# More constant products in TensorE's waits, and a bias product moved, in the last five layers of a gated cross-attention stack

## The chip, the cores and the metric

One core of a Trainium2 chip runs the whole program. The metric is the device time of one execution in microseconds (us): 343.19 us, the median of 3 runs (343.12 to 343.77).

## What is computed

The reference is a stack of four blocks on x, two batch elements of 512 rows by 128. Each block adds a gated cross-attention with 77 context rows per batch element and then a gated feed-forward layer; each of the eight layers begins with a layer norm.

```python
x = x + tanh(g_xattn[0]) * L0_xattn(layernorm(x), ctx)      # L0x
x = x + tanh(g_ffn[0])   * L0_ffn(layernorm(x))             # L0f: 8 experts, top 2
x = x + tanh(g_xattn[1]) * L1_xattn(layernorm(x), ctx)      # L1x: 16 heads
x = x + tanh(g_ffn[1])   * L1_ffn(layernorm(x))             # L1f: quantised
x = x + tanh(g_xattn[2]) * L2_xattn(layernorm(x), ctx)      # L2x: 16 heads, masked
x = x + tanh(g_ffn[2])   * L2_ffn(layernorm(x))             # L2f: ternary, gated
x = x + tanh(g_xattn[3]) * L3_xattn(layernorm(x), ctx)      # L3x: one head
x = x + tanh(g_ffn[3])   * L3_ffn(layernorm(x))             # L3f: best of 8 experts
```

The change touches L1f to L3f. The quantised layer L1f divides its whole input by one scale, rounds, multiplies, adds a bias, applies gelu, and does the same once more; each scale comes from the largest magnitude of a whole tensor:

```python
def quant(x):
    scale = maximum(max(abs(x)), 1e-6) / 127
    return round(x / scale), scale
def qlinear(x, w, b):
    xq, sx = quant(x); wq, sw = quant(w)
    return (xq @ wq.T + b) * (sw * sx)
h = gelu(qlinear(x, w1, b1)); out = qlinear(h, w2, b2)
```

## The kernel before

x stays in the core's memory as 8 tiles of 128 rows, four per batch element. Five engines each have their own instruction stream, written by hand in order, and meet by semaphores; there is no scheduler. What one engine's stream lists next waits for everything ahead of it on that engine.

PSUM's eight banks are split into three rings: `S` (four banks, products that are read soon), `TR` (two, transposes) and `O` (two, outputs). A ring hands its banks out in a fixed order of names, and `acquire(ring, name)` makes TensorE wait until the bank's last reader is done.

**The constant products.** `idle_work(bank, n)` (L997) issues n products of two constant tiles, 128x512 bf16, into a bank that the next real product overwrites. Nothing reads their result. The kernel has such blocks already in most layers, the last five among them; their matmul is L1000.

**L1f.** `m3_and_v3` does small products for a later layer. `total_max(0)` waits for the per-partition maximum, transposes it (L959), and after VectorE has reduced it spreads it to all partitions (L965). VectorE and ScalarE round the normed rows, TensorE transposes them (L972) and does eight up products (L1357), each read by ScalarE's gelu and then by VectorE's maximum (L1855). `total_max(1)` is the same for the second scale. Then the second bias goes into both `O` banks as a product of one row of ones with the bias (L1363, one partition), and the down products (L1372) are added on top, as VectorE finishes each quarter of the rounded hidden rows. VectorE's update (L1876) adds the result to x.

**L2x.** `transpose_rows` (L953), ScalarE's copy, `queries` (L1293), another copy, then for each of 8 tiles the scores of 16 heads in three pieces (L1255 and the mask's L1257), VectorE's maximum and subtraction (L1798, L1799), ScalarE's exponential, VectorE's sum, POOL's division, transposes (L980) and the weighted values (L1278).

**L2f.** Rows are rounded and transposed (L972), `gate_up` (L1382) makes two products per tile, ScalarE's silu and VectorE's product (L1893) follow, POOL and ScalarE round, `rounded_transposes` (L1392) and `down_2` (L1400) finish.

**L3x and L3f.** One-head attention (L1423 scores, L1439, L1431), read by VectorE (L1954). In L3f `rows_times_root` (L1460) forms the mean row, `pick` (L1467) the expert's scores, VectorE chooses (L1990) and copies that expert's weights; then for each batch element four up products (`up_3`, L1474) and the down products (`down_3`, L1484).

Of the kernel before, what the change touches and what calls it, by code (L numbers as in the profile page):

```python
# [25 lines left out]
TB = SEQ // P  # L26
T = B * TB
# [142 lines left out]
def program(nc, a, out):  # L170
    ctx = ExitStack()
    with ctx:
# [79 lines left out]
        lnT = sb("lnT", [P, T, P])  # L252
# [34 lines left out]
        xqT = sb("xqT", [P, T * P], BF16)  # L287
# [652 lines left out]
        def _(pe):  # L940
            def acquire(ring_, key):
                if ring_.reused(key):
                    pe.wait_ge(*ring_.freed_before(key))
                return ring_.bank(key)

            def transpose_rows(layer, b):

                key = ("lnT", layer, b)
                bank = acquire(TR, key)
                rows = x if layer in SCORED else ln  # L950
                pe.wait_ge(*(x_done(layer, b) if layer in SCORED else ln_done(layer, b)))
                for t in range(TB):
                    ins = pe.transpose(bank[:, t * P:t * P + P], rows[:, b * TB + t, :], ident[:, :])  # L953
                ins.then_inc(TR.full(key), 1)
# [42 lines left out]
            def idle_work(bank, n):  # L997

                for _ in range(n):
                    pe.matmul(bank[:, :].rearrange("p (c k) -> p c k", c=C), identb[:, :],  # L1000
                              onesb[:, :].unsqueeze(1).to_broadcast([P, C, P]), start=True, stop=True)
# [244 lines left out]
            def attention(layer):  # L1246
# [43 lines left out]
                def queries(b):  # L1290
                    bank = acquire(S, ("q2", b))
                    pe.wait_ge(*lnT_done("L2x", b))
                    pe.matmul(bank[:, :], w2x[:, 0, :], lnTf[:, b * SEQ:b * SEQ + SEQ],  # L1293
                              start=True, stop=True).then_inc(S.full(("q2", b)), 1)
# [6 lines left out]
                            transpose_chunks(("v2", bb, j), v2T[bb], c0, c1, ident)  # L1301

                if layer == "L2x":
                    transpose_rows("L2x", 0)
                    pe.wait_ge(*S.freed(("all", "w")))
                    queries(0)
                    pe.wait_ge(pen_ready, 1)
                    pe.wait_ge(*S.freed(("q2", 0)))
                else:
                    pe.wait_ge(*lnT_done("L1x", 0))  # L1310
# [33 lines left out]
                spread(i, hall[0:1, i:i + 1]).then_inc(S.full(("all", i)), 1)  # L1344

            m3_and_v3()
            idle_work(acquire(S, ("maxT", 0)), 8)
            total_max(0)
            idle_work(acquire(TR, ("xqT", "L1f", 0)), 5)
            for b in range(B):  # L1350
# [2 lines left out]
            for b in range(B):  # L1353
                pe.wait_ge(*TR.freed(("xqT", "L1f", b)))
                for c in range(C):
                    bank = acquire(S, ("h1", b, c))
                    pe.matmul(bank[:, :], fw1q[:, c * P:c * P + P], xqT[:, b * SEQ:b * SEQ + SEQ],  # L1357
                              start=True, stop=True).then_inc(S.full(("h1", b, c)), 1)
            idle_work(acquire(S, ("maxT", 1)), 7)
            total_max(1)  # L1360
            idle_work(acquire(O, ("L1f", 0)), 4)
            for b in range(B):
                pe.matmul(acquire(O, ("L1f", b))[:, :].rearrange("p (t d) -> p t d", t=TB), ones[0:1, :],  # L1363
                          b2_1[0:1, :].unsqueeze(1).to_broadcast([1, TB, D]), start=True, stop=False)
            for b in range(B):
                bank = O.bank(("L1f", b))
                for t in range(TB):
                    n = b * TB + t
                    if t % 2 == 0:
                        pe.wait_ge(hq_ready, n // 2 + 1)  # L1370
                    for c in range(C):
                        ins = pe.matmul(bank[:, t * D:t * D + D], hqb[:, c, n * P:n * P + P], fw2q[:, c, :],  # L1372
                                        start=False, stop=t == TB - 1 and c == C - 1)
                ins.then_inc(O.full(("L1f", b)), 1)
# [28 lines left out]
                    ins.then_inc(O.full(key), 1)  # L1403

            transpose_quantised("L2f", 0)
            gate_up(0)
            gate_up(1)
            gate_up(2)
            gate_up(3)
            transpose_quantised("L2f", 1)  # L1410
            for n in range(TB, T + 5):
                if n < T:
                    gate_up(n)
                if n - TB < T:
                    rounded_transposes(n - TB)
                if n > TB:
                    down_2(n - TB - 1)

            def scores_3(b):
                bank = acquire(S, ("s3", b))  # L1420
# [19 lines left out]
                ins.then_inc(TR.full(("aT3", b)), 1)  # L1440

            transpose_rows("L3x", 0)
            idle_work(acquire(TR, ("lnT", "L3x", 1)), 2)
            scores_3(0)
            transpose_rows("L3x", 1)
            idle_work(acquire(TR, ("aT3", 0)), 2)
            scores_3(1)
            idle_work(acquire(TR, ("aT3", 0)), 1)
            probabilities_3(0)
            idle_work(acquire(O, ("L3x", 0)), 1)  # L1450
            attention_out_3(0)
            probabilities_3(1)
            idle_work(acquire(O, ("L3x", 1)), 1)
            attention_out_3(1)

            def rows_times_root():
# [29 lines left out]
                ins.then_inc(O.full(("L3f", b, i)), 1)  # L1486

            pe.wait_ge(*loaded("l3f"))
            idle_work(acquire(S, "rows3"), 3)
            rows_times_root()  # L1490
            transpose_rows("L3f", 0)
            pick(0)
            idle_work(acquire(S, ("h3", 0, 0)), 4)
            for c in range(C):
                up_3(0, c)
            transpose_rows("L3f", 1)
            down_3(0, 0)
            pick(1)
            down_3(0, 1)
            for c in range(C):  # L1500
                up_3(1, c)
            for i in range(2):
                down_3(1, i)

# [574 lines left out]
```

## Time and profile before

| | |
|---|---|
| median of 3 runs | 343.19 us |
| the profiled execution, its own time | 342.71 us |
| its span in the trace | 341.0 us |
| mean granted TensorE clock | 0.905 of full |
| TensorE matmul busy | 281.6 us, 83% of the span |
| VectorE busy | 209.7 us, 61% |
| ScalarE busy | 141.9 us, 42% |
| GpSimd busy | 122.1 us, 36% |

The profiled execution took 1.7 us more than its span, which is the time around the program's first and last instruction. Times in rows are counted from the span's start. PE is TensorE, DVE VectorE, ACT ScalarE, POOL GpSimd. A row of the timeline gives start, duration, engine, line, operation, what it writes and reads, and how many instructions were merged; the bracket is the engine's idle time just before, and the instruction whose end let it go on. A matmul's duration runs to its last result, so products that follow each other overlap a little.

### The profile page before, as it was taken

What the parts mean: (1) busy time and instruction counts of PE and PEld (TensorE: products, weight loads), DVE (VectorE), ACT (ScalarE), POOL (GpSimd) and SP (SyncE); (2) the same over time, 40 slices, a digit from 0 to 9 for tenths busy, and PEclk for the clock granted to TensorE, in tenths of its full rate; (3) what the DMA queues carried; (4) which work ended last, traced back from release to release, by engine and by line L of the source; (5) the groups of instructions that cost most, each with busy time, mean ns of one, the idle gap of its engine ahead of it and who ended that gap; (6) DMA issues with size and microseconds to landing.
All of it is one profiled execution on the core that took longest, in us unless ns stands there. A gap on an engine that the chain in (4) does not pass through costs nothing.

```text
span 341.0 us, 5283 instructions
## 1 busy us (share of the span) xinstructions
PE 281.6 (83%) x1874; PEld 207.4 (61%) x1876; DVE 209.7 (61%) x584; ACT 141.9 (42%) x271; POOL 122.1 (36%) x132
## 2 busy tenths in 40 slices
PE   4989966699969998786998966998799763787995
PEld 1559755599768995454888832634476642566364
DVE  3756896701101121899997457949799789778531
ACT  1220863343522324464556328204546744652231
POOL 6640317546655451234346010112825612321100
PEclk9997998789979999799999979569799995878599
DMA  6930126777657614029100010000000000000001
GB/s 188 371 133 1 62 72 222 205 259 246 198 165 206 217 38 140 0 58 394 42 2 2 22 39 2 0 0 0 2 0 3 2 0 0 3 0 1 0 9 55
DMA packets 17911, 28.63 MB, mean 84 GB/s; under 512 B 3632, under 2 KB 10494, under 8 KB 17886
## 3 DMA queue, kind: packets, MB, share of 16 engines
q1 hardware_dynamic: 15972, 25.12, 22.1%
q0 software_dynamic: 1536, 3.02, 3.7%
q10 hardware_dynamic: 378, 0.16, 0.3%
q8 instruction: 15, 0.25, 0.3%
q14 instruction: 10, 0.08, 0.1%
HBM read 25.21 MB, written 3.08 MB: 83 GB/s over the span
## 4 chain that ended last, share of the span: by engine, by line
PE 47%; DVE 27%; issue 8%; ACT 6%; POOL 4%; DMA 3%; another core or an unknown queue 3%; SPq 0%; DVEq 0%; ACTq 0%; POOLq 0%
PE bank L1205 6%; PE bank L1213 5%; DVE psums L1804 4%; DVE pmax L1798 4%; DVE pr L1799 4%; PE bank L1000 4%; PE bank L980 3%; PE bank L1253 3%; PE bank L1474 3%; PE bank L1270 3%; PE bank L1484 2%; DVE hmax L1855 2%; ACT pr L818 2%; PE bank L953 1%
## 5 line engine op out<-in xcount | busy, mean ns | idle before, releaser
L572 POOL TENSOR_TENSOR rstd<-var,minus_half 128x4 f32<-128x4 f32 x16 | 16.5, 1032 | 88.9 <-DVE var L1524 88.7
L597 POOL TENSOR_TENSOR pr<-pr,psums 128x1232 f32<-128x1232 f32 x12 | 27.0, 2250 | 40.6 <-DVE psums L1806 40.6
L1776 DVE COPY acc<-bank 128x128 f32<-128x128 f32 x23 | 6.7, 292 | 46.2 <-PE bank L1213 26.8
L648 POOL DMA_INDIRECT yt<-acc,back x23 | 22.6, 983 | 25.6 <-DVE acc L1776 22.9
L1798 DVE TENSOR_REDUCE pmax<-bank 128x6 f32<-128x462 f32 (+1 forms) x48 | 26.9, 561 | 7.2 <-PE bank L1257 6.2
L686 ACT ACTIVATE prT<-bank 128x512 f32<-128x512 f32 (+1 forms) x48 | 22.1, 486 | 21.8 <-PE bank L980 21.5
L635 POOL DMA_INDIRECT pr<-lnd,source x23 | 23.9, 1037 | 17.4 <-DVE source L1730 10.7
L980 PE MATMUL bank<-ident,pr 128*128 128x128 f32 (+1 forms) x140 | 22.4, 289 | 7.8 <-ACT prT L689 6.9
L790 ACT ACTIVATE prT<-bank 128x512 f32<-128x512 f32 x23 | 13.8, 598 | 36.2 <-PE bank L1205 22.5
L1205 PE MATMUL bank<-prT,experts 128*128 128x128 f32 x184 | 26.3, 287 | 1.2 <-issue 1.2
L1000 PE MATMUL bank<-onesb,identb 128*128 128x512 bf16 x81 | 25.4, 444 | 0.4 <-ACT hT L869 0.3
L818 ACT ACTIVATE pr<-pr,rstd 128x1232 f32<-128x1232 f32 x12 | 15.9, 1322 | 23.1 <-DVE pr L1799 22.9
L1213 PE MATMUL bank<-experts,prT 128*128 128x128 f32 x184 | 25.3, 285 | 0.0
L1213 PEld LDWEIGHTS bank<-experts,prT 128*128 128x128 f32 x184 | 24.1, 203 | 1.9 <-issue 1.7
L1205 PEld LDWEIGHTS bank<-prT,experts 128*128 128x128 f32 x184 | 23.8, 201 | 2.1 <-issue 2.1
L980 PEld LDWEIGHTS bank<-ident,pr 128*128 128x128 f32 (+1 forms) x140 | 16.8, 145 | 13.2 <-POOL pr L597 6.9
L1255 PE MATMUL bank<-k2blk,hq_prod 128*128 128x462 f32 (+1 forms) x48 | 22.8, 559 | 1.7 <-DVE pr L1799 1.0
L1799 DVE TENSOR_TENSOR pr<-bank,pmax 128x462 f32<-128x462 f32 (+1 forms) x36 | 21.1, 586 | 1.2
L1253 PE MATMUL bank<-m,lnT 128*128 128x462 f32 (+1 forms) x48 | 20.0, 554 | 1.3 <-ACT lnT L679 0.7
L1270 PE MATMUL bank<-n,prT 128*128 128x128 f32 (+1 forms) x160 | 19.3, 276 | 0.5 <-ACT prT L689 0.5
L1270 PEld LDWEIGHTS bank<-n,prT 128*128 128x128 f32 (+1 forms) x160 | 18.5, 192 | 0.8 <-ACT prT L689 0.8
L1804 DVE TENSOR_REDUCE psums<-pr 128x16 f32<-128x1232 f32 x12 | 17.1, 1428 | 0.3 <-ACT pr L818 0.3
(347 smaller groups left out, 570.6 us busy)
## 6 DMA issues: line engine op xcount, KB each, us to landing
experts<-in_w SPq DMA_DIRECT2D x23, 512.0 KB
experts<-in_w SPq DMA_DIRECT2D x2, 2048.0 KB
lnd<-ln SPq DMA_DIRECT2D x4, 256.0 KB, 2.9
experts<-yt SPq DMA_DIRECT2D x4, 256.0 KB, 4.0
x<-in_x SPq DMA_DIRECT2D x2, 256.0 KB, 3.7
wkv<-in_wk SPq DMA_DIRECT2D x1, 512.0 KB, 7.3
wkv<-in_wv SPq DMA_DIRECT2D x1, 512.0 KB, 5.8
wqT<-in_wqT SPq DMA_DIRECT2D x1, 512.0 KB, 6.4
```

Source lines behind the costliest of these rows:

```text
L597: pool.tensor_tensor(v, v, psums[:, n % 4, 1, :].unsqueeze(2).to_broadcast([P, H, R]), ALU.mult).then_inc(p_ready, 1)
L635: pool.indirect_dma_start(out=xs[:, j % NX, :], out_offset=None, in_=lnd, in_offset=bass.IndirectOffsetOnAxis(ap=source[:, j:j + 1], axis= ...
L980: ins = pe.transpose(bank[0:n, (c - c0) * P:(c - c0 + 1) * P], src[:, c * P:c * P + n], id_[:, :])
L1000: pe.matmul(bank[:, :].rearrange("p (c k) -> p c k", c=C), identb[:, :], onesb[:, :].unsqueeze(1).to_broadcast([P, C, P]), start=True, sto ...
L1205: ins = pe.matmul(bank[:, c * P:c * P + P], experts[:, j % NW, 0, c * P:c * P + P], xgT[:, j // 2 % 2, j % 2 * P:(j % 2 + 1) * P], start=T ...
L1213: ins = pe.matmul(bank[:, 0:D], hb[:, j % 3, c, :], experts[:, j % NW, 1, c * P:c * P + P], start=(c == 0), stop=(c == C - 1))
L1253: ins = pe.matmul(o, lnT[:, n, :], m1[:, n // TB, h0 * R:h1 * R], start=True, stop=True)
L1255: pe.matmul(o, q2T[:, n // TB, n % TB * P:(n % TB + 1) * P], k2blk[:, n // TB, h0:h1, :], start=True, stop=False)
L1270: ins = pe.matmul(o, prT[0:k, n % 2, c, :], n1[0:k, n // TB, c, :], start=(c == 0), stop=(c == CH - 1))
L1798: step(dve.tensor_reduce(pmax[:, n % 4, h0:h1], v, AX, ALU.max))
L1799: dve.tensor_tensor(pr4[n % 4][:, h0 * R:h1 * R].rearrange("p (h r) -> p h r", h=h1 - h0), v, bc(pmax[:, n % 4, h0:h1], R), ALU.subtract). ...
L1804: step(dve.tensor_reduce(psums[:, n % 4, 0, :], pr4[n % 4].rearrange("p (h r) -> p h r", h=H), AX, ALU.add))
```

## The change

72 more constant products stand in TensorE's stream, in blocks that grow or are new; each new block comes with the `acquire` of the bank it writes. In L1f the seven products between the last up product and `total_max(1)` are gone, two products follow each of the four up products of the second batch element, and the bias products come ahead of `total_max(1)` instead of behind it, with five constant products between. Nothing changes on the other engines or in the DMAs. The diff without its unchanged lines (`...` marks what is left out):

```diff
                 if layer == "L2x":
+                    idle_work(acquire(TR, ("lnT", "L2x", 0)), 4)
                     transpose_rows("L2x", 0)
                     pe.wait_ge(*S.freed(("all", "w")))
+                    idle_work(acquire(S, ("q2", 0)), 3)
                     queries(0)
                     pe.wait_ge(pen_ready, 1)
+                    idle_work(acquire(S, ("L2x", 0, 0)), 3)
                     pe.wait_ge(*S.freed(("q2", 0)))
...
             m3_and_v3()
-            idle_work(acquire(S, ("maxT", 0)), 8)
+            idle_work(acquire(S, ("maxT", 0)), 14)
             total_max(0)
...
                     pe.matmul(bank[:, :], fw1q[:, c * P:c * P + P], xqT[:, b * SEQ:b * SEQ + SEQ],
                               start=True, stop=True).then_inc(S.full(("h1", b, c)), 1)
-            idle_work(acquire(S, ("maxT", 1)), 7)
-            total_max(1)
-            idle_work(acquire(O, ("L1f", 0)), 4)
+                    if b == 1:
+                        idle_work(acquire(O, ("L1f", 0)), 2)
             for b in range(B):
                 pe.matmul(acquire(O, ("L1f", b))[:, :].rearrange("p (t d) -> p t d", t=TB), ones[0:1, :],
                           b2_1[0:1, :].unsqueeze(1).to_broadcast([1, TB, D]), start=True, stop=False)
+            idle_work(acquire(S, ("maxT", 1)), 5)
+            total_max(1)
+            idle_work(acquire(TR, ("lnT", "L2x", 0)), 8)
...
             transpose_quantised("L2f", 0)
+            idle_work(acquire(S, ("gate", 0)), 3)
             gate_up(0)
...
             gate_up(3)
+            idle_work(acquire(TR, ("xqT", "L2f", 1)), 15)
             transpose_quantised("L2f", 1)
+            idle_work(acquire(TR, ("guT", 0)), 3)
...
                     down_2(n - TB - 1)
+                if T <= n < T + 2:
+                    idle_work(acquire(TR, ("guT", n - TB + 1)), 3)
...
-            idle_work(acquire(TR, ("lnT", "L3x", 1)), 2)
+            idle_work(acquire(TR, ("lnT", "L3x", 1)), 3)
...
-            idle_work(acquire(TR, ("aT3", 0)), 1)
+            idle_work(acquire(TR, ("aT3", 0)), 2)
             probabilities_3(0)
-            idle_work(acquire(O, ("L3x", 0)), 1)
+            idle_work(acquire(O, ("L3x", 0)), 3)
...
-            idle_work(acquire(O, ("L3x", 1)), 1)
+            idle_work(acquire(O, ("L3x", 1)), 3)
...
-            idle_work(acquire(S, "rows3"), 3)
+            idle_work(acquire(S, "rows3"), 8)
             rows_times_root()
...
-            idle_work(acquire(S, ("h3", 0, 0)), 4)
+            idle_work(acquire(S, ("h3", 0, 0)), 7)
...
+            idle_work(acquire(TR, ("lnT", "L3f", 1)), 2)
             transpose_rows("L3f", 1)
...
+            idle_work(acquire(O, ("L3f", 1, 0)), 3)
             for i in range(2):
                 down_3(1, i)
```

TensorE's order in L1f, from the last up products to the down products, before (L1000 is a constant product, L1357 and after the change L1360 an up product, L959 and L965 the second maximum, L1363 and L1365 the bias, L1372 and L1377 the down products):

```order
L1357 MATMUL bank<-xqT,fw1q 128x512 x8
L1000 MATMUL bank<-onesb,identb 128x512 x7
L959 MATMUL bank<-ident,hmax 1x128
L965 MATMUL bank<-hall,ones 128x1
L1000 MATMUL bank<-onesb,identb 128x512 x4
L1363 MATMUL bank<-b_1,ones 128x512 x2
L1372 MATMUL bank<-fw2q,wkv 128x128 x32
```

The same place after the change, from the last of the eight up products on:

```order
L1360 MATMUL bank<-xqT,fw1q 128x512
L1000 MATMUL bank<-onesb,identb 128x512 x2
L1365 MATMUL bank<-b_1,ones 128x512 x2
L1000 MATMUL bank<-onesb,identb 128x512 x5
L959 MATMUL bank<-ident,hmax 1x128
L965 MATMUL bank<-hall,ones 128x1
L1000 MATMUL bank<-onesb,identb 128x512 x8
L1377 MATMUL bank<-fw2q,wkv 128x128 x32
```

The bias has moved ahead of the maximum, and eight constant products stand where four and the bias stood.

TensorE's order from L1f's last product into L2x, as a piece of the difference (L953 transposes the rows, L1293 is the query product, L1255 and L1257 the first scores):

```order
-L953 MATMUL bank<-ident,x 128x128 x4
+L953 MATMUL bank<-ident,x 128x128 x4
+L1000 MATMUL bank<-onesb,identb 128x512 x3
 L1293 MATMUL bank<-lnT,w2x 128x512
+L1000 MATMUL bank<-onesb,identb 128x512 x3
 L1255 MATMUL bank<-k2blk,hq_prod 128x462
 L1257 MATMUL bank<-penalty,identb 128x462
```

Three constant products now stand ahead of the query product and three ahead of the first scores; four more stand ahead of the transposes.

## Rows read from the trace of the kernel before

**Rows 1.** Page, part 4: the chain that ended last, by engine.

```profile
PE 47%; DVE 27%; issue 8%; ACT 6%; POOL 4%; DMA 3%; another core or an unknown queue 3%; SPq 0%; DVEq 0%; ACTq 0%; POOLq 0%
```

**Rows 2.** Stretches: length, busy PE, PEld, DVE, ACT, POOL, granted clock, DMA, GB/s.

```profile
201.00:204.40 3.40, 2.95 (x13) 1.53 (x13) 1.85 (x7) 1.65 (x3) 0.00 (x0) 0.50 0.00 0
...
211.20:214.60 3.40, 2.91 (x11) 1.34 (x11) 2.43 (x6) 2.43 (x3) 0.00 (x0) 1.00 0.00 0
214.60:228.30 13.70, 12.19 (x48) 6.84 (x47) 8.43 (x28) 1.42 (x3) 2.02 (x2) 0.50 0.00 0
...
242.00:245.30 3.30, 3.30 (x10) 1.93 (x9) 2.90 (x5) 1.42 (x3) 3.30 (x3) 0.50 0.02 5
245.40:282.90 37.50, 31.64 (x334) 21.11 (x334) 31.59 (x72) 21.99 (x42) 14.98 (x10) 1.00 0.00 1
283.00:293.10 10.10, 5.92 (x26) 4.15 (x27) 8.52 (x20) 5.73 (x10) 2.74 (x4) 0.50 0.00 0
...
300.00:303.40 3.40, 3.12 (x17) 2.02 (x15) 2.57 (x15) 2.56 (x4) 1.04 (x1) 0.50 0.00 0
303.40:313.60 10.20, 7.74 (x54) 5.51 (x53) 8.16 (x36) 2.70 (x5) 2.02 (x2) 1.00 0.00 1
313.70:323.80 10.10, 9.53 (x24) 4.62 (x24) 6.30 (x28) 2.14 (x4) 1.16 (x1) 0.50 0.00 0
```

**Rows 3.** Timeline of L1f, first maximum and transposes.

```profile
199.86 0.27 PE L959 MATMUL bank<-ident,hmax 128*1 128x128 f32 x1 [1.68 <-DVE hmax L1833]
...
200.87 2.23 PE L1000 MATMUL bank<-onesb,identb 128*128 128x512 bf16 x5
...
201.89 0.43 DVE L1847 TENSOR_SCALAR xqb<-wqT 128x512 bf16<-128x512 f32 x1
...
202.89 1.06 PE L972 MATMUL bank<-identb,xqb 128*128 128x128 bf16 x8
```

**Rows 4.** Timeline of L1f, second maximum, bias and update.

```profile
208.30 1.68 PE L1000 MATMUL bank<-onesb,identb 128*128 128x512 bf16 x7 [0.28 <-ACT hT L869]
...
211.23 0.27 PE L959 MATMUL bank<-ident,hmax 128*1 128x128 f32 x1 [1.24 <-DVE hmax L1858]
...
213.21 2.39 PE L1363 MATMUL bank<-b,ones 1*128 1x512 f32 x4
...
217.52 0.75 DVE L1876 SCALAR_TENSOR_TENSOR x<-bank,wsc,x 128x512 f32<-128x512 f32 x1 [0.52 <-PE bank L1372]
```

**Rows 5.** Timeline of L2x, transposes to scores, and its later wait.

```profile
218.91 1.06 PE L953 MATMUL bank<-ident,x 128*128 128x128 f32 x4
...
220.75 2.05 PE L1293 MATMUL bank<-lnT,w2x 128*128 128x512 f32 x2 [0.78 <-ACT lnT L679]
...
225.83 0.64 DVE L1798 TENSOR_REDUCE pmax<-bank 128x6 f32<-128x462 f32 x1 [3.86 <-PE bank L1257]
...
227.76 0.64 DVE L1798 TENSOR_REDUCE pmax<-bank 128x6 f32<-128x462 f32 x1 [0.61 <-PE bank L1257]
...
246.68 0.64 DVE L1798 TENSOR_REDUCE pmax<-bank 128x6 f32<-128x462 f32 x1 [1.71 <-PE bank L1257]
```

**Rows 6.** Timeline of L2f, three waits.

```profile
286.49 0.59 PE L972 MATMUL bank<-identb,xqb 128*128 128x128 bf16 x4 [4.44 <-DVE xqb L1919]
...
291.06 0.75 DVE L1893 SCALAR_TENSOR_TENSOR pr<-bank,tsc,prT 128x512 f32<-128x512 f32 x1 [0.81 <-ACT prT L882]
...
295.02 0.75 DVE L1893 SCALAR_TENSOR_TENSOR pr<-bank,tsc,prT 128x512 f32<-128x512 f32 x1 [0.86 <-ACT prT L882]
```

**Rows 7.** Timeline of L3x and L3f.

```profile
304.27 0.91 DVE L1954 SCALAR_TENSOR_TENSOR att_all<-bank,rstd,cb_rows 128x77 f32<-128x77 f32 x4 [0.44 <-PE bank L1423]
...
313.37 1.59 PE L1460 MATMUL bank<-rstd,x 128*128 128x1 f32 x8 [0.84 <-POOL rstd L572]
...
316.18 0.15 DVE L1990 SCALAR_TENSOR_TENSOR sc<-bank,br 1x8 f32<-1x8 f32 x1 [0.70 <-PE bank L1467]
...
318.43 6.38 PE L1474 MATMUL bank<-lnT,hq_prod 128*128 128x512 f32 x8 [0.57 <-issue]
...
324.64 0.60 PE L953 MATMUL bank<-ident,ln 128*128 128x128 f32 x4
...
329.89 3.67 PE L1474 MATMUL bank<-lnT,hq_prod 128*128 128x512 f32 x8
```

## The prediction

> **What bounds the kernel now.** I read the page first, for the chain that ended last [rows 1]: nearly half of it is TensorE (47%), a quarter VectorE (27%). No engine is the bound throughout; the two hand the work back and forth, so what one instruction of the chain gains reaches the end if its successor is waiting for it.
>
> Then I cut the last 140 us into stretches of one clock level [rows 2]. TensorE's granted clock is a share of 2.4 GHz, and every such stretch is at 1.00 or at 0.50, that is 2.4 or 1.2 GHz. Six stretches are at 0.50: 3.4 + 13.7 + 3.3 + 10.1 + 3.4 + 10.1 = 44.0 us, and in the two long ones that matter most (214.6 to 228.3 and 313.7 to 323.8) TensorE is busy 12.2 of 13.7 and 9.5 of 10.1 us. So these five layers run their products at half speed for almost a third of their time. What TensorE did before a fall: it stood idle for 1.68 us up to 199.86 ahead of the fall at 201.0, for 1.24 us up to 211.23 ahead of the one at 214.6, and from 282.05 on (286.49 - 4.44) ahead of the one at 283 [rows 3, 4, 6]. The row of 211.2 to 214.6 warns that busy is not enough: TensorE was busy 2.91 of 3.4 us there and the clock fell at the end; most of it was the bias product, which uses one partition (1x512, 2.39 us) [rows 4].
>
> Last, the timeline for the waits of the others on TensorE in those stretches; they price what comes back [rows 3 to 7].
>
> **What a constant product costs.** One is 128x512 bf16: 7 took 1.68 us at full clock, 0.24 each [rows 4]; 5 took 2.23 at half, 0.45 each [rows 3]. The change adds 72 of them. It issues no DMA and moves nothing on POOL's, SP's, ACT's or VectorE's streams. A block costs nothing where it ends before TensorE's next input; past that, TensorE's whole queue slips behind it.
>
> **The sum, in the order of the program.**
>
> 1. First maximum. The block ahead grows from 8 to 14: 6 x 0.24 = 1.44 us in an idle time of 1.68 [rows 3], no overrun. With the clock up, the next 5 products take 1.2 instead of 2.23 us and end at 202.1, before the rounded rows are there (201.89 + 0.43 = 202.32), so the transposes start at 202.37 and not at 202.89: 0.5. They take 1.06 us at half clock, and ScalarE waits for the first four: 0.2 more. **0.7** (bounds 0.5 and 0.8).
>
> 2. The bias. Now it stands behind the second maximum and VectorE's update waits 0.52 us for the down product behind it [rows 4]. Moved ahead, it lies in the wait for the maximum: **0.5**, since VectorE's own rounding is next late (bounds 0.3 and 0.52). The price: four passes of 512, at 3.67/8 = 0.46 us each [rows 7], 1.84 us, plus the same 7 constant products (1.68). The up products end at 208.30 - 0.28 = 208.02, and 208.02 + 3.52 = 211.54 against 211.23, when the maximum's transpose starts now. **-0.1** (0 to -0.3; successive products overlap their ends, so I take the low side). Everything in this stretch moves with the up products, so the margin is the same after step 1. The eight products behind the maximum are hidden by VectorE's rounding: the maximum's steps take about 1.0 us (199.86 to 200.87 the first time [rows 3]), so even at half clock they end at 211.23 + 1.0 + 3.6 = 215.8, and VectorE can't update before 217.52 - 0.52 = 217.0.
>
> 3. To the first scores of the next attention. From the updated rows (217.52 + 0.75 = 218.27) to VectorE's first score maximum (225.83) it takes 7.6 us, of which VectorE waits 3.86 [rows 5], all at half clock. The transposes start 0.64 us late, behind the down product; four constant products will still stand there, I take 0.3 of it back. Transposes: 1.06 to 0.60 (the same at full clock [rows 7]), 0.46. The query product: 2.05 to 2 x 0.46 + 0.1 = 1.0, 1.05. The first head (two passes and a bf16 product): at half about 2.05 + 0.45, at full 2 x 0.46 + 0.24 = 1.16; scaled by 462/512, 1.1 less. Then VectorE's second wait of 0.61 goes, because a head then takes TensorE less than VectorE's two instructions of 0.64. 0.3 + 0.46 + 1.05 + 1.1 + 0.61 = **3.5** (2.9 to 4.1). From there VectorE is the bound and keeps the lead.
>
> 4. In that attention VectorE waits once more, 1.71 us at 246.68, for scores that were late in the half-clock stretch of 242.0 to 245.3 [rows 2, 5]. No product is added there. Whether the clock falls again, 3.5 us earlier in the program, the rows cannot say; bounds 0 and 1.7, I take the middle, **0.9**.
>
> 5. The ternary layer. Fifteen products fill a wait of 4.44 us [rows 6]: 3.6 us at full clock, no overrun. VectorE's waits of 0.81 and 0.86 for ScalarE, which itself waited for products at half clock, go: **1.7** (1.2 to 1.9, the upper end with the last products at full clock). The groups of three lie in waits for ScalarE's copies and for POOL; without that cover each would cost its 0.7 us.
>
> 6. The third attention: VectorE's wait of 0.44 [rows 7]. The new products fill its gaps and may run a little past the next input; I take **0.3** of it (0 to 0.44).
>
> 7. The last layer. Three products and an idle time of 0.84 us precede the mean product at 313.37; 5 more need 1.2: an overrun of at most 0.36, **-0.2**. With the clock up, the pick comes earlier, until VectorE (which waited 0.70 for it) is late itself: **0.65** (0.4 to 0.7). The up product of the first batch element takes 6.38 us at half clock and 3.67 at full, the same eight passes of the second [rows 7]: **2.7** (2.2 to 2.9).
>
> Sum: 0.7 + 0.5 - 0.1 + 3.5 + 0.9 + 1.7 + 0.3 - 0.2 + 0.65 + 2.7 = 10.65 us. The profiled execution took 342.71 us; that gives 332.1. The median of the runs is 343.19, 0.5 above it, and 343.19 - 10.65 = **332.5 us** is the forecast.
>
> The waits that `acquire` puts ahead of a block are for banks read long before. The one to check is the bank of the last layer's first output, ahead of the last three products: VectorE frees it during the up product, and the next real product waits for it anyway.
>
> **A rule against this sum.** TensorE is busy for only 5.92 of 10.1 us in the half-clock stretch at 283, and VectorE 8.52 [rows 2]; so part of the 44.0 us costs nothing now. The Trainium skill, page "TensorE: Matmul & The Clock Gate", section "Terms", puts the penalty at the whole throttled time multiplied by one minus the clock's share; by it the sum would be 22 us.
>
> **The rivals.**
> - *The clock falls in one or two stretches all the same.* The weakest place is the one with the bias: after the change, TensorE has there 1.8 us of one-partition work, five products and the maximum's two small ones, and the row of 211.2 to 214.6 shows such a mix ending in a fall. If the clock then stays down to the scores, step 3 is lost: 332.5 + 3.5 = 336.0. If it falls where the second attention ends, with nothing added, half speed on about 2 us of transposes and products there: 334.5. For it: that row. Against: eight full products follow directly. 334 to 336.5.
> - *The fill overruns; slower.* If the clock is at 1.2 GHz when a block is entered and the block does not lift it, a product costs 0.45: fifteen take 6.75 us against 4.44 idle (2.3 late), and eight before the mean product 3.6 against 0.81 + 0.84 (1.95 late). With no gain elsewhere, 343.19 + 4.25 = 347.4. It decides as soon as these two entries are at half clock. Against: the clock is 1.00 from 245.4 to 282.9 and from 303.4 to 313.6, so both are entered at full clock [rows 2].
> - *The clock rises and the time does not*, because others are late anyway: 343.2. For it: VectorE's 27% of the chain. Against: its waits of 3.86, 0.61, 1.71, 0.81, 0.86 and 0.70 us are for TensorE or what TensorE held up.
> - *All half-clock time is path*: every stretch at 1.2 GHz shrinks to half, 44.0/2 = 22 us, 321.2. Against: TensorE idles 4.44 us in one of them and waits for VectorE there [rows 6].
>
> **How the numbers follow.** Forecast 0.66, partial fall 0.27, overrun 0.03, no change 0.02, all of it 0.02. The upper bounds of the steps add up to 13 us (330.2), the lower ones to 6.6 (336.6), which takes in the partial falls. Range 330.3 to 337.0. A measurement can tell about 0.2% of this kernel from no change, 0.7 us: faster 0.66 + 0.27 + 0.02 = 0.95, same 0.02, slower 0.03.
>
> **What would show it.** Right: clock 1.00 from the second maximum to the scores and through the last layer; the first up product of the last layer near 3.7 us; VectorE's first score maximum some 4.6 us earlier; no wait of 0.81 and 0.86 in the ternary layer. Wrong: a fall right after the second maximum that lasts to the scores; a constant product still running when its next real product has its input; more than 0.4 us lost at the maximum or before the mean product. A time above 337 would say that the fill does not hold the clock.

## The result

The changed kernel took 334.35 us (median of 10 runs, 332.27 to 337.49), the kernel before, timed beside it, 343.15 (10 runs, 337.52 to 347.40). The ratio is 0.9861, with an interval of 0.9801 to 0.9921; like every ratio below it leaves out runs more than 1.5% above the fastest of their kernel, and of the widely scattered runs before that leaves the two best, so it sets the change against 338.9 us. The medians are 8.8 us apart, a ratio of 0.974. In the course of the study, which used several chips, the kernel before ran 86 times (333.3 to 347.4, mean 341.6, standard deviation 3.1) and the changed one 22 times (332.3 to 339.3, mean 334.6, 1.8). The means differ by 7.0 us, give or take 1.0 (95%, from these deviations): a ratio of 0.9795. The forecast was 332.5 us and a gain of 10.65.

The page of the changed kernel, the chain that ended last, by engine:

```profile
PE 51%; DVE 25%; issue 9%; ACT 6%; POOL 4%; DMA 3%; SPq 0%; DVEq 0%; POOLq 0%; ACTq 0%; another core or an unknown queue 0%
```

The stretches of one clock level from the first product of the small set ahead of L1f to the end (columns as in [rows 2]):

```profile
195.40:212.40 17.00, 14.69 (x71) 6.53 (x71) 11.91 (x34) 9.87 (x17) 1.18 (x2) 1.00 0.10 32
212.50:215.80 3.30, 3.08 (x9) 1.44 (x10) 2.46 (x6) 2.10 (x1) 0.00 (x0) 0.50 0.00 0
215.90:232.90 17.00, 14.97 (x81) 7.93 (x79) 15.17 (x40) 3.18 (x4) 4.26 (x3) 1.00 0.00 0
233.00:236.30 3.30, 3.30 (x10) 2.09 (x9) 3.23 (x6) 1.64 (x3) 0.00 (x0) 0.50 0.00 0
236.40:331.20 94.80, 81.32 (x638) 52.93 (x638) 72.23 (x205) 47.83 (x85) 29.98 (x25) 1.00 0.02 7
```

Two stretches at 0.50 (1.2 GHz), 6.6 us in all, stand where 44.0 us stood [rows 2], and none after 236.3. The share of TensorE in the chain rose from 47% to 51%; the constant products themselves make up 4% of the chain before and 6% after.

The timeline of the changed kernel, the rows that answer to [rows 3 to 7]:

```profile
197.61 3.20 PE L1000 MATMUL bank<-onesb,identb 128*128 128x512 bf16 x14
201.19 0.27 PE L959 MATMUL bank<-ident,hmax 128*1 128x128 f32 x1 [0.39 <-DVE hmax L1845]
202.20 1.25 PE L1000 MATMUL bank<-onesb,identb 128*128 128x512 bf16 x5
203.79 0.72 PE L972 MATMUL bank<-identb,xqb 128*128 128x128 bf16 x8 [0.34 <-DVE xqb L1859]
208.98 1.98 PE L1365 MATMUL bank<-b,ones 1*128 1x512 f32 x4
210.90 1.25 PE L1000 MATMUL bank<-onesb,identb 128*128 128x512 bf16 x5
211.99 0.27 PE L959 MATMUL bank<-ident,hmax 128*1 128x128 f32 x1
213.21 3.19 PE L1000 MATMUL bank<-onesb,identb 128*128 128x512 bf16 x8
218.00 0.75 DVE L1888 SCALAR_TENSOR_TENSOR x<-bank,wsc,x 128x512 f32<-128x512 f32 x1
219.16 0.60 PE L953 MATMUL bank<-ident,x 128*128 128x128 f32 x4
220.54 1.10 PE L1293 MATMUL bank<-lnT,w2x 128*128 128x512 f32 x2
223.60 0.64 DVE L1810 TENSOR_REDUCE pmax<-bank 128x6 f32<-128x462 f32 x1 [1.14 <-PE bank L1257]
242.57 0.64 DVE L1810 TENSOR_REDUCE pmax<-bank 128x6 f32<-128x462 f32 x1 [0.53 <-PE bank L1257]
282.37 0.38 PE L972 MATMUL bank<-identb,xqb 128*128 128x128 bf16 x4 [1.20 <-DVE xqb L1931]
305.29 1.89 PE L1000 MATMUL bank<-onesb,identb 128*128 128x512 bf16 x8
305.79 1.01 POOL L572 TENSOR_TENSOR rstd<-var,minus_half 128x4 f32<-128x4 f32 x1 [7.05 <-DVE var L1536]
307.02 0.95 PE L1470 MATMUL bank<-rstd,x 128*128 128x1 f32 x8
311.34 3.67 PE L1484 MATMUL bank<-lnT,hq_prod 128*128 128x512 f32 x8 [0.81 <-issue]
320.09 3.67 PE L1484 MATMUL bank<-lnT,hq_prod 128*128 128x512 f32 x8
```

Five constant products at 202.20 take 1.25 us where they took 2.23 [rows 3]; the query product takes 1.10 instead of 2.05 and VectorE's first score wait is 1.14 instead of 3.86 [rows 5]; the wait before the ternary layer's second transposes still has 1.20 us left [rows 6]; the last layer's first up product takes 3.67 instead of 6.38 [rows 7]. The eight products at 213.21 took 3.19 us: the clock fell at 212.5, during the second maximum, after the bias on one partition.

These two profiled executions bear the sum out as a whole. From the first product of the small set (`bank<-k3T,w3x`, at 194.11 before and 195.43 after) to the end they take 146.9 and 135.8 us, 11.1 apart. The runs, though, do not differ by that much: 7.0 us in the means. The experiments are about this difference.

### The profile page after: what moved, and what is told of

It reads as the page before. It is cut to its first block, busy times and chain, and to the rows that moved or that the text cites. A ratio compares the mean times of both kernels' runs of the same rounds, so it can differ in the third digit from the quotient of the medians.

```text
span 331.2 us, 5428 instructions
## 1 busy us (share of the span) xinstructions
PE 285.3 (86%) x1945; PEld 209.5 (63%) x1948; DVE 207.7 (63%) x584; ACT 141.6 (43%) x271; POOL 122.7 (37%) x132
## 4 chain that ended last, share of the span: by engine, by line
PE 51%; DVE 25%; issue 9%; ACT 6%; POOL 4%; DMA 3%; SPq 0%; DVEq 0%; POOLq 0%; ACTq 0%; another core or an unknown queue 0%
PE bank L1205 8%; PE bank L1000 6%; PE bank L1213 6%; DVE pmax L1810 4%; DVE psums L1816 4%; DVE pr L1811 4%; PE bank L1253 3%; PE bank L980 3%; PE bank L1270 3%; PE bank L1494 2%; PE bank L1484 2%; ACT pr L818 2%; PE bank L1180 1%; DMA experts<-yt 1%; DMA pr<-lnd,source 1%
## 5 line engine op out<-in xcount | busy, mean ns | idle before, releaser
L1000 PE MATMUL bank<-onesb,identb 128*128 128x512 bf16 x153 | 42.0, 404 | 0.1
L1205 PE MATMUL bank<-prT,experts 128*128 128x128 f32 x184 | 28.3, 302 | 1.3 <-issue 1.3
L1205 PEld LDWEIGHTS bank<-prT,experts 128*128 128x128 f32 x184 | 25.7, 215 | 2.0 <-issue 2.0
L1000 PEld LDWEIGHTS bank<-onesb,identb 128*128 128x128 bf16 x153 | 15.0, 104 | 16.3 <-issue 6.4
L1255 PE MATMUL bank<-k2blk,hq_prod 128*128 128x462 f32 (+1 forms) x48 | 21.8, 537 | 1.9 <-DVE pr L1811 1.6
L1253 PE MATMUL bank<-m,lnT 128*128 128x462 f32 (+1 forms) x48 | 20.8, 570 | 1.7 <-DVE pr L1811 1.0
```

The costliest lines, as they stand in the source:

```text
L1205: ins = pe.matmul(bank[:, c * P:c * P + P], experts[:, j % NW, 0, c * P:c * P + P], xgT[:, j // 2 % 2, j % 2 * P:(j % 2 + 1) * P], start=T ...
L1253: ins = pe.matmul(o, lnT[:, n, :], m1[:, n // TB, h0 * R:h1 * R], start=True, stop=True)
```

## The experiments

**How they are read.** Beside the times, each profile is cut in two at marks that every version has: the *early part* from the product `bank<-k3T,w3x` to the first score maximum of L2x's fifth tile (246.68 in [rows 5]), which holds steps 1 to 4 of the prediction, and the *late part* from there to the end, steps 5 to 7. What lies ahead of the first mark is the same code in all versions but e9. "Low" is the time at 1.2 GHz in that part. All in us. The runs of e1 to e4, of e5 to e8 and of e9 to e12 were taken on three chips, each set with runs of the kernel before beside it; the last column gives the median of those, and a median is best compared with the one in its own row.

| kernel | first mark at | early part, low | late part, low | runs: median (lowest to highest, count) | before beside it |
|---|---|---|---|---|---|
| before, first profile | 194.11 | 52.6, 20.5 | 94.3, 23.9 | 343.15 (337.52 to 347.40, 10) | – |
| before, second (e1) | 196.33 | 47.5, 10.2 | 93.4, 17.1 | 341.22 (337.04 to 344.95, 6) | 341.49 |
| before, third (e11) | 199.65 | 50.4, 13.7 | 94.0, 20.6 | 341.04 (337.79 to 345.80, 13) | 339.30 |
| early fill only (e2) | 197.25 | 46.9, 0 | 94.0, 20.6 | 337.30 (332.37 to 340.07, 6) | 341.49 |
| late fill only (e3) | 195.61 | 50.7, 13.6 | 89.8, 3.5 | 335.79 (331.81 to 337.92, 6) | 341.49 |
| bias moved only (e4) | 194.91 | 47.4, 6.8 | 93.1, 17.3 | 342.33 (337.13 to 344.42, 6) | 341.49 |
| no fill in the last five layers (e7) | 194.96 | 49.2, 17.1 | 95.0, 27.3 | 345.73 (340.83 to 348.92, 6) | 342.21 |
| the change | 195.43 | 47.1, 6.8 | 88.6, 0 | 334.35 (332.27 to 337.49, 10) | 343.15 |
| the change, second (e5) | 200.26 | 47.0, 3.4 | 88.6, 0 | 334.67 (332.33 to 339.27, 12) | 342.21 |
| bias over 128 partitions (e6) | 195.72 | 47.9, 3.4 | 89.8, 3.4 | 333.85 (331.45 to 337.38, 12) | 342.21 |
| two blocks doubled (e8) | 195.10 | 47.1, 6.8 | 91.7, 0 | 336.70 (335.39 to 340.45, 12) | 342.21 |
| bias moved back (e10) | 197.03 | 50.1, 6.8 | 88.6, 0 | 337.17 (330.54 to 340.36, 6) | 339.30 |
| ternary layer unfilled (e12) | 195.55 | 46.9, 0 | 90.7, 10.5 | 335.50 (331.37 to 338.54, 8) | 339.30 |
| more fill (e9) | 193.57 | 46.7, 0 | 88.6, 0 | 330.34 (328.57 to 333.54, 6) | 339.30 |

**e1_before_again and e11_before_third: the kernel before, drawn again.** No edit.

> The kernel before, unchanged, profiled and timed once more. Theory 1 (the half-clock stretches belong to the kernel; what scatters is the three layers ahead): from the first product for the later layer (bank<-k3T,w3x) to the end 146.9 us again, within 1, with the clock low over the same work as in the first profile. Theory 2 (the first profile was one draw: where the clock falls differs from execution to execution): the low stretches lie elsewhere, and that part takes between 141 and 150 us; the ratio of the two sets of runs of one kernel is 1.00, but with an interval of about half a per cent or more.

> The kernel before, a third draw. From the product bank<-k3T,w3x to the fifth tile's first score maximum the first two profiles took 52.6 and 47.5 us, and from there to the end 94.3 and 93.4. Theory 2: the first part again anywhere between 47 and 53, the second within 93 to 95. Theory 1: 52.6 was the rule and 47.5 the exception: 51 to 53.

The ratios of this kernel to itself were 1.001 (0.9891 to 1.0128) and 1.0131 (1.0034 to 1.0229): two sets of runs of one kernel can differ by over 1% here. The stretches of e1, from the first mark on:

```profile
196.30:204.00 7.70, 5.57 (x32) 3.04 (x31) 5.14 (x20) 1.45 (x5) 1.18 (x2) 1.00 0.19 68
204.10:210.90 6.80, 6.05 (x20) 1.90 (x19) 4.47 (x10) 5.60 (x10) 0.00 (x0) 0.50 0.01 2
...
217.80:221.10 3.30, 3.17 (x27) 2.75 (x24) 3.16 (x14) 0.10 (x1) 0.00 (x0) 0.50 0.00 0
221.20:282.50 61.30, 47.75 (x396) 29.61 (x396) 53.32 (x119) 31.84 (x57) 26.64 (x19) 1.00 0.00 1
282.70:289.40 6.70, 5.13 (x22) 3.48 (x23) 5.71 (x13) 3.24 (x5) 1.36 (x2) 0.50 0.00 0
...
310.00:320.10 10.10, 9.53 (x23) 4.62 (x23) 6.23 (x28) 2.14 (x4) 1.16 (x1) 0.50 0.00 0
```

and its timeline:

```profile
196.33 0.43 PE L1096 MATMUL bank<-k3T,w3x 128*128 128x154 f32 x2
...
219.90 1.06 PE L953 MATMUL bank<-ident,x 128*128 128x128 f32 x4
221.74 1.10 PE L1293 MATMUL bank<-lnT,w2x 128*128 128x512 f32 x2 [0.78 <-ACT lnT L679]
...
224.82 0.64 DVE L1798 TENSOR_REDUCE pmax<-bank 128x6 f32<-128x462 f32 x1 [1.46 <-PE bank L1257]
...
243.79 0.64 DVE L1798 TENSOR_REDUCE pmax<-bank 128x6 f32<-128x462 f32 x1 [0.54 <-PE bank L1257]
```

The same instructions as in [rows 5], and yet the clock is up again before the query product, which takes 1.10 us and not 2.05; VectorE waits 1.46 and not 3.86 for its first scores and 0.54 and not 1.71 for the fifth tile's. The long low stretch of 214.6 to 228.3 [rows 2] is not in this execution. In the third (e11) it is 10 us long and begins some 2.5 us earlier, counted from the first mark, so it lies over the bias and the down products and ends before the query product (the stretch, then rows of the timeline):

```profile
217.80:227.80 10.00, 9.46 (x44) 5.40 (x42) 7.15 (x20) 2.60 (x2) 0.57 (x1) 0.50 0.00 0
...
219.11 3.78 PE L1363 MATMUL bank<-b,ones 1*128 1x512 f32 x4
224.81 0.75 DVE L1876 SCALAR_TENSOR_TENSOR x<-bank,wsc,x 128x512 f32<-128x512 f32 x1 [2.61 <-PE bank L1372]
228.04 1.10 PE L1293 MATMUL bank<-lnT,w2x 128*128 128x512 f32 x2 [0.78 <-ACT lnT L679]
231.12 0.64 DVE L1798 TENSOR_REDUCE pmax<-bank 128x6 f32<-128x462 f32 x1 [1.86 <-PE bank L1257]
```

There VectorE waits 2.61 us for the update and not 0.52 [rows 4], and 1.86 for the scores and not 3.86. So theory 1 fell: the early part of the kernel before takes 52.6, 47.5 or 50.4 us, by where the clock falls. The late part hardly moves, 93.4 to 94.3, and the last layer's first up product ran at half clock in all three (6.38 us in [rows 7]; here e1, then e11):

```profile
314.62 6.44 PE L1474 MATMUL bank<-lnT,hq_prod 128*128 128x512 f32 x8 [0.57 <-issue]
321.62 6.28 PE L1474 MATMUL bank<-lnT,hq_prod 128*128 128x512 f32 x8 [0.58 <-issue]
```

**e5_after_again: the changed kernel, drawn again.** No edit.

> The changed kernel once more. Theory 2 (where the clock falls differs between executions, and the change takes most falls out of the last five layers): the part from the product bank<-k3T,w3x to the end takes 135.8 us again, within 1.5 (the kernel before gave 146.9 and 140.9 in two profiles), the runs scatter by less than half as much as those of before, median 334 to 335 against 341 to 343. Theory 1 (a fixed gain of 10.65): median 10 to 11 us below that of before.

Early and late part came out as in the first profile within 0.1 us. The median held and lies 7.5 us below the one beside it; the ratio is 0.993 (0.988 to 0.9979) where the first was 0.9861, as the 29 runs beside it reach down to 334.6 us. The scatter (a deviation of 1.8 us over both sets, against 3.1) shrank, though by less than the half that was expected. In these two profiles what is left lies ahead of the first mark, which the same code reached at 195.4 in the one and at 200.3 in the other.

**e2_first and e3_late: half of the change each.** In e2 the diff's lines for L1f and L2x alone, in e3 those from L2f on alone.

> Only the part of the change in the quantised layer and ahead of the second attention's first scores, the bias product's move included; the later layers as before. Theory 1: the steps 1 to 4 of the prediction, 5.5 us of the 11.1 that the two profiles differ by in the last five layers: about 337.6 against 343.2, ratio 0.984. Theory 2: the gain depends on how far the clock would have fallen there, 2 to 6 us, ratio 0.983 to 0.994, with wide scatter left by the unfilled later layers.

> Only the blocks of the ternary layer, the third attention and the last layer; the quantised layer as before. Theory 1: the steps 5 to 7, 5.1 to 5.6 us: about 337.8 against 343.2, ratio 0.984; the first up product of the last layer 3.7 us. Theory 2: 2 to 6 us, as some executions of the kernel before do not run those layers at half clock. If e2 and e3 add up to the whole change, the parts do not depend on each other.

The ratios were 0.9869 (0.9745 to 0.9994) and 0.9887 (0.9769 to 1.0006). In the profiles the parts do not depend on each other: e2 has the early part of the changed kernel (46.9) and the late part of the one before (94.0), e3 an early part like that of before (50.7) and a late part of 89.8, which is 1.2 above the changed kernel's 88.6, with one fall in the second attention (270.3 to 273.7). The times agree with that as far as their scatter lets them: 337.3 and 335.8 against 341.5 beside them.

**e4_bias_only and e10_bias_back: the bias alone.** e4 moves the bias ahead of the maximum in the kernel before:

```diff
+            for b in range(B):
+                pe.matmul(acquire(O, ("L1f", b))[:, :].rearrange("p (t d) -> p t d", t=TB), ones[0:1, :],
+                          b2_1[0:1, :].unsqueeze(1).to_broadcast([1, TB, D]), start=True, stop=False)
             idle_work(acquire(S, ("maxT", 1)), 7)
             total_max(1)
-            idle_work(acquire(O, ("L1f", 0)), 4)
-            for b in range(B):
-                pe.matmul(acquire(O, ("L1f", b))[:, :].rearrange("p (t d) -> p t d", t=TB), ones[0:1, :],
-                          b2_1[0:1, :].unsqueeze(1).to_broadcast([1, TB, D]), start=True, stop=False)
+            idle_work(acquire(TR, ("lnT", "L2x", 0)), 4)
```

e10 takes the changed kernel and puts these three lines behind the block of eight again.

> Only the bias product's move ahead of the second maximum; the blocks keep the sizes that they have in the kernel before. Theory 1 (step 2): VectorE's wait of 0.52 goes and little else, 0.3 to 0.5 us, ratio 0.999. Theory 2: the same, lost in the scatter. A rival of both: the bias, on one partition, now follows the up products in a stretch without much else, and the clock falls there earlier: 1 to 3 us slower.

> The changed kernel with the bias product behind the second maximum and its eight constant products, as the kernel before has it; every block keeps its size. Step 2: VectorE's update waits for the down product again, 0.5 us slower than the changed kernel; as 8 products and 1.9 us of bias now follow the maximum, 1 us at most. If the move does nothing, the same.

e4: ratio 1.0054 (0.9899 to 1.0208), early part 47.4 against 47.5 in the comparable draw e1; the move alone is not to be seen in the times. e10: 0.9785 (0.9722 to 0.9848), a median of 337.2 from runs of 330.5 to 340.4, 2.1 below the one beside it. Its early part takes 50.1, 2.9 more than that of the change, and two waits of VectorE stand out in it:

```profile
220.98 0.75 DVE L1888 SCALAR_TENSOR_TENSOR x<-bank,wsc,x 128x512 f32<-128x512 f32 x1 [1.80 <-PE bank L1377]
...
247.09 0.64 DVE L1810 TENSOR_REDUCE pmax<-bank 128x6 f32<-128x462 f32 x1 [1.75 <-PE bank L1257]
```

The clock had fallen at 214.9, over the constant products and the bias behind the maximum, and the update waits 1.80 us for them, which puts it 1.4 us later than in the change. The second wait, 1.2 us above the change's 0.53, comes from a fall at 242.2 in the second attention, where the change added nothing. Over all profiles with the bias behind the maximum the update waited 0.52, 2.61, 1.23, 0.86 and 1.80 us (before, e11, e3, e7, e10) and once not at all (e1); in the eight with the bias ahead of it no profile shows such a wait. What the move alone is worth in the time of the whole kernel stays open.

**e6_bias_wide: the bias over all partitions.**

```diff
-                pe.matmul(acquire(O, ("L1f", b))[:, :].rearrange("p (t d) -> p t d", t=TB), ones[0:1, :],
-                          b2_1[0:1, :].unsqueeze(1).to_broadcast([1, TB, D]), start=True, stop=False)
+                pe.matmul(acquire(O, ("L1f", b))[:, :].rearrange("p (t d) -> p t d", t=TB), ident[:, :],
+                          b2_1[:, :].unsqueeze(1).to_broadcast([P, TB, D]), start=True, stop=False)
```

> The changed kernel with the bias product written over all 128 partitions (identity times the bias that every partition holds) instead of one: the same four passes of 512 columns. If the thin bias product is why the clock still fell at the second maximum in the profile after (at 212.5), it does not fall there now, and the runs are 0.3 to 1 us faster, as the eight products behind the maximum are hidden either way. If it is the wait's place in the program and not the product, the clock falls all the same and the time is that of the changed kernel.

```profile
209.17 1.88 PE L1365 MATMUL bank<-b,ident 128*128 128x512 f32 x4
...
195.70:240.10 44.40, 36.78 (x185) 18.90 (x185) 36.84 (x90) 19.51 (x29) 9.21 (x8) 1.00 0.03 13
```

The clock stayed at 2.4 GHz through the whole quantised layer and the first scores, with the four passes of the bias about as long (1.88 us, in the change 1.98); it fell twice in the second attention instead (at 240.2 and 267.5). With the thin bias moved ahead and the full early fill it fell behind the second maximum in three of five profiles (the change, e5, e8: at 212.5, 217.9 and 212.2, each time 17.1 to 17.6 us behind the first mark), and not in the two others (e2, e12). With the wide bias it fell there in neither of two (this one and e9). So neither theory is settled: the thin product does not always let the clock fall, and two profiles are too few to say that the wide one never does. The time does not tell them apart either: 333.85 against 334.67 beside it (ratio to the kernel before 0.9875, 0.9803 to 0.9947).

**e7_no_fill: no constant product from L1f on.** All `idle_work` lines of the last five layers left out.

> The kernel before without any constant product in the last five layers (11 blocks, 38 products gone). If the fill is what holds the clock, the last five layers run at half clock for longer still: 3 to 8 us slower than before, 345 to 350. If the blocks of before did little, as its runs scatter anyway, 340 to 344.

Ratio 1.0308 (1.0191 to 1.0426), 345.7 against 342.2. The blocks that the kernel had already were worth some 3.5 us in the medians. The profile, of the fastest of its six runs (340.83), shows only part of that: the late part is 1.1 longer than the mean of the three profiles of before (93.9), and the early part lies within their spread. In it the last layers run at half clock nearly from L3x to the second up product:

```profile
300.30:320.60 20.30, 15.27 (x59) 11.96 (x59) 12.95 (x59) 4.05 (x8) 3.18 (x3) 0.50 0.01 1
```

**e8_fill_double: two blocks that outlast their waits.**

```diff
-            idle_work(acquire(TR, ("xqT", "L2f", 1)), 15)
+            idle_work(acquire(TR, ("xqT", "L2f", 1)), 30)
...
-            idle_work(acquire(S, "rows3"), 8)
+            idle_work(acquire(S, "rows3"), 16)
```

> The changed kernel with two blocks doubled: 30 instead of 15 products ahead of the ternary layer's second transposes and 16 instead of 8 ahead of the mean product. At 0.22 us each and full clock, 15 more overrun a wait of 1.2 us left by 2.1 us, and 8 more cost 1.7: 3.8 us slower than the changed kernel, about 338. If the blocks ran at half clock, it would be twice that and more, 343 to 346. If TensorE were not on the path there, no difference.

```profile
277.43 6.64 PE L1000 MATMUL bank<-onesb,identb 128*128 128x512 bf16 x30
...
306.69 3.62 PE L1000 MATMUL bank<-onesb,identb 128*128 128x512 bf16 x16
```

The late part grew from 88.6 to 91.7, 3.1 us, the median by about 2 to 336.7 against 334.7 in e5, and 342.2 for the kernel before (ratio 1.0003, 0.9951 to 1.0054). 3.8 had been expected. The blocks ran at full clock, 0.22 us a product, and most of the overrun arrives at the end: a block that outlasts its wait costs time. The change itself overruns a little in two places. Its eight products before the mean product hold that back by 0.2 us (its input is there at 306.80, it starts at 307.02), as step 7 had put it. Its four ahead of the transposes in L2x hold those back by 0.4 (218.75 and 219.16); from the update to the first scores e4, which has none of the new blocks and had the clock up, takes 0.2 us less than the change.

**e12_l2f_bare: the ternary layer unfilled.** The changed kernel without its blocks of 3, 15, 3 and twice 3.

> The changed kernel without the new blocks of the ternary layer (3, 15, 3 and twice 3 products). Step 5: 1.7 us slower than the changed kernel, from the fifth tile's first score maximum to the end 90.3 instead of 88.6 us. If the ternary layer's clock does not matter to the time, 88.6.

```profile
281.80:288.50 6.70, 5.54 (x24) 3.78 (x25) 5.75 (x11) 3.63 (x6) 1.36 (x2) 0.50 0.00 0
295.50:298.70 3.20, 3.06 (x16) 2.05 (x16) 2.40 (x13) 2.65 (x4) 1.04 (x1) 0.50 0.00 0
```

The clock falls there again, and the late part takes 90.7 us, 2.1 more than with the blocks; step 5 had put 1.7 on it. The times (335.5, ratio 0.9772, 0.9722 to 0.9821) are too scattered to show 2 us.

**e9_fill_more: more waits filled.** e6 with more blocks: ahead of the first group, ahead of the first attention, inside the third tile's scores of both attentions, and behind the second batch element's transposes in both:

```diff
+            idle_work(acquire(TR, ("xgT", 0)), 10)
             group(0)
...
-            idle_work(acquire(S, ("L1x", 0, 0)), 6)
+            idle_work(acquire(S, ("L1x", 0, 0)), 14)
...
+                        if n == 2 and i == 2:
+                            idle_work(acquire(O, (layer, 0)), 6 if layer == "L2x" else 3)
...
                     if n == 1:
                         transpose_rows(layer, 1)
+                        idle_work(acquire(O, (layer, 0)), 1 if layer == "L2x" else 12)
```

> The changed kernel with the bias over all partitions, and constant products in more waits: 10 ahead of the first expert block's transposes, 14 instead of 6 and then 3 and 12 in the first 16-head attention, 6 and 1 in the second. In the profiles so far the clock also fell in those places (137 and 157 us, 232 us). Theory 2 with the fill as its remedy: 1 to 3 us faster than the changed kernel's 334.6, less scatter. If those waits are covered by VectorE and the DMAs anyway: the same as e6_bias_wide, 334.

330.34 us (328.57 to 333.54), ratio 0.9719 (0.9681 to 0.9757): the best ratio of all versions, with no fall from the first mark to the end. The kernel before beside it had a median of 339.3, lower than in the other sets; the gain on it is 9.0 us, where the change had 8.8 and 7.5, so a lead of 4 us over the changed kernel is not shown. From the first mark to the end this profile takes 135.3 us and the changed kernel's two 135.8 and 135.6: what more it gained lies ahead of the mark.

```profile
193.60:328.90 135.30, 116.65 (x815) 70.31 (x813) 105.34 (x288) 64.60 (x109) 35.46 (x30) 1.00 0.03 9
```

## Why the prediction was right and wrong

The time fell inside the range and on the side that was given; the size of the gain was wrong: 10.65 us foretold, 7.0 in the mean of all runs. That the time also lies in the band of the first rival, the partial falls (334 to 336.5), says nothing for that rival's price: the clock did fall in two stretches of the changed profile, but its early part of 47.1 us is only 0.2 above the 46.9 of e2 and e12, which had no such fall. The range held by luck in part: the term that failed, below, was 2.6 us too large, and the room kept for falls that cost nearly nothing took that in.

**The step that failed is the first reading, and with it the size of step 3.** "So these five layers run their products at half speed for almost a third of their time" took the 44.0 us of one execution for a property of the kernel. The second execution of the same kernel had 27.3 us at half clock there, the third 34.3, and the falls lay over other work. The two long stretches were not alike: the one in the last layer came back in all three profiles, the one between the quantised layer and the scores did not.

Against the first profile the change shows 5.4 us in the early part, where steps 1 to 4 together came to 5.5. The five profiles without the new early blocks say what these steps were worth on average (from start to start, in us):

| | first mark to VectorE's update (steps 1, 2) | to its first score maximum (step 3) | to the fifth tile's (step 4) |
|---|---|---|---|
| before, first profile | 23.41 | 8.31 | 20.85 |
| before, second (e1) | 22.59 | 5.90 | 18.97 |
| before, third (e11) | 25.16 | 6.31 | 18.97 |
| late fill only (e3) | 24.34 | 6.30 | 20.09 |
| bias moved only (e4) | 23.01 | 5.38 | 18.97 |
| mean of these five | 23.70 | 6.44 | 19.57 |
| mean of the change, e2, e5, e8, e12 | 22.44 | 5.62 | 18.96 |
| difference | 1.3 | 0.8 | 0.6 |
| foretold | 1.1 | 3.5 | 0.9 |

Step 3, the largest term of the sum, was worth 0.9 us and not 3.5, its second wait of 0.61 counted in, which lies in the last column and was there in the first profile only. Steps 1 and 2 came out at their price in the mean, and step 4 at about half of it: its wait was 0.54 instead of 1.71 in e1, e11 and e4 without a product added. In all, the early part gained 2.7 us, from 0.3 to 5.5 by the execution. The same code was worth half of its price, because in some executions the clock is up by itself where the first profile had it down. The range should have been built from several executions; the three first runs, within 0.65 us of each other, hid a scatter of 9.9 us in the ten runs that they belong to.

**Step 2** missed its size in the shown profile: VectorE's wait of 0.52 went, but the clock fell in the second maximum, after the thin bias, where the first rival had it fall, and the lead of 0.73 us at the first gelu had become 0.84 at the update and not 1.1. Without that fall (e2, e12) the lead there, against the same first profile, is 1.05. That rival's price was too high: the eight products lifted the clock again before the scores.

**Steps 5 to 7** held: 5.15 us foretold, and the late part is 93.8 on average without the new late blocks (three of before, e2, e4: 94.3, 93.4, 94.0, 94.0, 93.1) and 88.6 with them where the clock did not fall (the change, e5, e10), 5.2 less. In e3 and e6, which have the same blocks, it fell once more in the second attention and the late part took 89.8; over all five it is 4.7 less. With the 2.7 of the early part that makes 7.4 us, which fits the 7.0, give or take 1.0, of the runs. The up product went from 6.38 to 3.67 us as written, and e12 gives the ternary layer 2.1 of it.

**The overrun rival** does not decide at this size: e8 has to double two blocks to lose 3.1 us. That the clock rises and the time does not was the truth in part, in the early part of executions like e1. The rule of the Trainium skill, page "TensorE: Matmul & The Clock Gate", section "Terms", that the penalty is the throttled time multiplied by one minus the clock's share, gives too much here: 37.4 us less at half clock (44.0 - 6.6) between the first profiles of the two kernels would by that estimate be 18.7 us, and from the first mark to the end they are 11.1 apart.

Two sums in the prediction are slightly off: the first head of step 3 gives 1.2 and not 1.1, and the lower bounds add up to 6.8, with the overrun of 0.36 taken in, and not to 6.6. Neither changes the account.

What decides where the clock falls in one execution stays open, and no run tried to steer it. The time at half clock ahead of the first mark differs as well, from 13.7 us (e9, with more blocks there) to 34.1 (e2, e11). It does not explain by itself when the mark is reached: the changed kernel's two profiles had 30.7 us each there and came to it at 195.4 and 200.3.

## What to carry to other kernels

Where a profile shows the clock at half speed, take several profiles before pricing a stretch: what comes back every time is worth its price, what wanders is worth its share. Filling waits with products that nobody reads pays where the block ends before its wait does, and here it bought evenness as well as speed: a deviation of 1.8 us for 3.1.

## What was not expected of the hardware

One program on one core varies between 333.3 and 347.4 us over 86 runs, and within each of the four sets beside other versions by 9.9 us or more. The scatter goes with the clock: for 76 of these runs the mean granted clock is on record, from 0.894 to 0.943, and it correlates with the time at -0.92, some 2.2 us for each 0.01. Its mean is 0.915, and 0.953 for the changed kernel. A stretch can have TensorE busy for 2.91 of 3.4 us and still end in a fall [rows 2]; whether the product on one partition in it is the cause, e6 leaves open.
